# Half 1's second inverse sums behind unit 0's scaled rows, a filter in two transfers, and three smaller moves

### What does this kernel compute?

```python
def _L0_attn_ref(x, t):
    L = 2 * n
    xf = jnp.fft.rfft(x, n=L, axis=1)
    tf = jnp.fft.rfft(t, n=L, axis=0)
    y = jnp.fft.irfft(xf * tf[None], n=L, axis=1)[:, :n, :]
...
def _L0_ffn_ref(x, w_shared_in, w_shared_out, w1_shared, w2, w_gate, gate_bias):
    shared_out = _swiglu(fx @ w_shared_in) @ w_shared_out
    probs = jax.nn.softmax(fx @ w_gate + gate_bias, axis=-1)
    top_val, top_idx = jax.lax.top_k(probs, K)          # K = 2 of 8 experts
    hid = _swiglu(fx @ w1_shared)
    for e in range(E):
        routed_out = routed_out + wdense[:, e:e + 1] * (hid @ w2[e])
...
    x = _layernorm(x + _L0_attn_ref(x, L0_attn_t))
    x = _layernorm(x + _L0_ffn_ref(x, ...))
    x = _layernorm(x + _L1_attn_ref(x, ...))
    x = _layernorm(x + _L1_ffn_ref(x, ...))
```

### Which lines change?

- The filter's 512 taps come in two transfers of two 128-row blocks each, with a semaphore each; VectorE's first difference waits for the first alone. The host's layout follows.
- VectorE does `scale_rows(0)` before `inverse_transform(1, 1)`, not after.
- TensorE does inverse block 2 of half 1 before `hidden_routed(0)`, and `turn_gates(0)` is no longer between its halves. ScalarE's `keep_inverse(1, 2)` goes ahead of `silu(0, 1)`, and `copy_gates(0)` ahead of `table_products(3)`.
- In unit slot 3, ScalarE copies the transposed channels of group 6 before `normalise(2)`, not after it; group 7 stays behind.

```diff
+T_PARTS = [[0, 3], [1, 2]]
...
-            sp.dma_start(t_in, d["L0_attn_t"]).then_inc(t_loaded, 16)
+            for part in range(2):
+                source = d["L0_attn_t"][P * 2 * P * part:P * 2 * P * (part + 1)].rearrange("(p n c) -> p n c", p=P, c=P)
+                sp.dma_start(t_in[:, T_PARTS[part][0]:T_PARTS[part][1] + 1:T_PARTS[part][1] - T_PARTS[part][0]], source).then_inc(t_loaded[part], 16)
             load_fwd(sp, 0)
...
             transform_block(1, "i", 1)
+            transform_block(1, "i", 2)
             hidden_routed(0)
-            transform_block(1, "i", 2, lambda: turn_gates(0))
+            turn_gates(0)
             transform_block(1, "i", 3)
...
                 if n in NEXT_TURN:
                     factor_products(1)
+                for k in TURN_SLOT.get(n, ())[:1]:
+                    copy_channels(1, k)
                 if n:
                     normalise(n - 1)
...
-                for k in TURN_SLOT.get(n, ()):
+                for k in TURN_SLOT.get(n, ())[1:]:
                     copy_channels(1, k)
...
             keep_inverse(1, 1)
+            keep_inverse(1, 2)
             silu(0, 1)
+            copy_gates(0)
             table_products(3)
-            copy_gates(0)
-            keep_inverse(1, 2)
             table_products(4)
...
                 if piece == 0:
-                    dve.wait_ge(t_loaded, 16)
+                    dve.wait_ge(t_loaded[0], 16)
                     ts_(t0[0:1, :], t0[0:1, :], 1.0, None, ADD).then_inc(dve_t, 1)
                     dve.wait_ge(dve_t, after(T_DVE, "delta"))
                     tt(U[:, 3, 0, :], t0, t2, SUB).then_inc(dve_t, 1)
+                    dve.wait_ge(t_loaded[1], 16)
                     tt(U[:, 3, 1, :], t1, t3, SUB).then_inc(dve_t, 1)
...
             inverse_transform(1, 0)
+            scale_rows(0, {})
             inverse_transform(1, 1)
-            scale_rows(0, {})
             hidden(1, 0)
```

More of the change, by code:

```diff
@@ L333, in build @@
         x_loaded = [[sem(f"x_loaded{h}_{n}") for n in range(len(X_PARTS))] for h in range(2)]
-        t_loaded, param_loaded = sem("t_loaded"), sem("param_loaded")
+        t_loaded, param_loaded = [sem(f"t_loaded{part}") for part in range(2)], sem("param_loaded")
         fwd_loaded = [sem(f"fwd_loaded{i}") for i in range(3)]
@@ L1752, in laid_out @@
     if name == "L0_attn_t":
-        return value.reshape(TAPS // P, P, P)[T_ORDER].transpose(1, 0, 2)
+        t = value.reshape(TAPS // P, P, P)[T_ORDER].transpose(1, 0, 2)
+        return np.concatenate([t[:, part].reshape(-1) for part in T_PARTS])
     return value
```

### What did one profiled run look like?

How to read it: one execution, slowest core, us unless ns; L and a number is a source line. 1 busy time by engine, 2 the same in 40 slices (tenths; PEclk the granted TensorE clock), 3 DMA queues, 4 the chain that set the end, 5 groups by cost and what they waited for, 6 DMA issues and landing times.

```text
span 276.5 us, 5355 instructions
## 1 busy us (share of the span) xinstructions
PE 267.7 (97%) x1811; PEld 223.5 (81%) x1811; DVE 221.2 (80%) x471; ACT 175.0 (63%) x618; POOL 162.5 (59%) x239
## 2 busy tenths in 40 slices
PE   8899999989999999989999999999999999999993
PEld 8898888758688786968887888787969696977993
DVE  4999999897987869897997899689968575965811
ACT  2439477767538869678857795779667765441333
POOL 4989966972898765647795579557953120110112
PEclk9999999999999999999999999999999999999998
DMA  6981000004995000770193039104920592099102
GB/s 203 399 229 39 1 2 0 0 0 160 426 416 229 0 2 1 297 316 0 62 420 136 2 135 418 62 0 154 417 84 0 204 397 90 5 396 286 44 2 73
DMA packets 14874, 42.23 MB, mean 153 GB/s; under 512 B 1792, under 2 KB 9600, under 8 KB 10752
## 3 DMA queue, kind: packets, MB, share of 16 engines
q1 hardware_dynamic: 14560, 41.83, 39.9%
q10 hardware_dynamic: 288, 0.07, 0.1%
HBM read 39.53 MB, written 2.36 MB: 152 GB/s over the span
## 4 chain that ended last, share of the span: by engine, by line
PE 83%; DVE 6%; ACT 3%; DMA 2%; POOL 2%; issue 1%; SPq 1%; POOLq 0%; DVEq 0%
PE ps L661 37%; PE ps L530 12%; PE ps L603 9%; PE ps L634 5%; PE ps L657 5%; PE ps L647 4%; PE ps L558 4%; PE ps L540 2%; DMA third<-in_fwd 2%; DVE third L1633 2%; PE ps L580 1%; PE ps L567 1%; PE ps L489 1%; PE ps L588 1%; DVE second L1668 1%
## 5 line engine op out<-in xcount | busy, mean ns | idle before, releaser
L661 PE MATMUL ps<-w_out,third 128*128 128x128 f32 x704 | 89.6, 275 | 0.1
L661 PEld LDWEIGHTS ps<-w_out,third 128*128 128x128 f32 x704 | 83.9, 192 | 0.4 <-DVE third L1633 0.3
L1633 DVE TENSOR_TENSOR third<-ps,first 128x512 f32<-128x512 f32 x88 | 54.1, 680 | 3.2 <-DMA first<-gates 3.0
L893 ACT ACTIVATE first<-ps 128x512 f32<-128x512 f32 x32 | 19.2, 600 | 26.0 <-PE ps L603 15.1
L1243 POOL TENSOR_TENSOR ve<-ssq,eps 128x4 f32<-128x4 f32 x15 | 3.0, 199 | 49.9 <-ACT xy L925 49.8
L603 PE MATMUL ps<-xT,w_sin 128*128 128x512 f32 (+1 forms) x76 | 30.9, 534 | 0.0
L661 PE MATMUL ps<-w_out,second 128*128 128x128 f32 x192 | 26.7, 275 | 0.0
L657 PEld LDWEIGHTS ps<-w_out,first 128*128 128x128 f32 x128 | 20.5, 191 | 6.7 <-issue 6.7
L657 PE MATMUL ps<-w_out,first 128*128 128x128 f32 x128 | 24.7, 275 | 0.0
L661 PEld LDWEIGHTS ps<-w_out,second 128*128 128x128 f32 x192 | 24.0, 192 | 0.0
L933 ACT ACTIVATE xy<-ps,rs 128x128 f32<-128x128 f32 x60 | 17.1, 373 | 9.5 <-POOL rs L1247 9.5
(11 more groups left out here) (245 smaller groups left out, 610.0 us busy)
## 6 DMA issues: line engine op xcount, KB each, us to landing
first<-gates SPq DMA_DIRECT2D x32, 1024.0 KB, 8.0
out<-xy SPq DMA_DIRECT2D x7, 256.0 KB, 5.5
xy<-in_L_attn_x SPq DMA_DIRECT2D x2, 512.0 KB, 7.1
w_out<-in_L_ffn_w SPq DMA_DIRECT2D x2, 512.0 KB
third<-in_inv SPq DMA_DIRECT2D x1, 896.0 KB, 8.1
xy<-in_L_attn_x SPq DMA_DIRECT2D x2, 384.0 KB, 7.6
third<-in_fwd SPq DMA_DIRECT2D x2, 256.0 KB, 4.6
third<-in_fwd SPq DMA_DIRECT2D x1, 384.0 KB, 6.7
```

The costliest lines, as they stand in the source:

```text
L661: last_ = mm(target[:, at], hs[(EXPERTS * n + e) % 16][:, at], w_out[l][:, 1 + e], start=False, stop=(e == EXPERTS - 1))
L893: run(sil[kind], gate_ps[:], ACT.Silu).then_inc(silu_done, 1)
L1633: tt(hs[(EXPERTS * n + e) % 16], rows[:], wbc[n % 2][:, e], MUL).then_inc(scaled, 1)
```

### How long did it take before?

| | before |
|---|---|
| time, median of 3 runs | 278.73 us (278.55 to 278.97) |
| profiled execution, its own time | 278.46 us |
| its span | 276.5 us |
| granted TensorE clock, mean | 0.996 |
| TensorE (PE) busy | 267.7 us, 97% |
| VectorE (DVE) busy | 221.2 us, 80% |
| ScalarE (ACT) busy | 175.0 us, 63% |
| GpSimd (POOL) busy | 162.5 us, 59% |

### What did the forecast say?

TensorE is busy 97% of the span, so time goes only where a wait reaches it. Sum: 278.7 + 4.8 (scaled rows) - 1.3 (copies) + 0.1 (filter), inverse block 0, = 282.3 us, range 280.2 to 284.0.

### What happened to the run time?

Run time went up by 1.6%.

| | before | after |
|---|---|---|
| time, median | 278.85 us (4 runs, 278.55 to 281.95) | 284.51 us (4 runs, 282.16 to 287.42) |
| ratio | | 1.0159, 95% interval 1.0108 to 1.0211 |
| profiled execution | 278.46 us, span 276.5 | 283.99 us, span 282.0 |
| PE busy | 267.7 us | 269.6 us |

The changed kernel is slower. The ratio is taken without one disturbed run, the 287.42 us, so it does not follow from the medians in the table. By the ratio the kernel is 278.85 x 0.0159 = 4.4 us slower, between 3.0 and 5.9. That puts the time at 283.3 us, 1.0 above the forecast of 282.3.

The account below looks back on a forecast made before the run.

Parts of the forecast that it names:

- main step: VectorE's scaled rows of unit 0 put before half 1's second inverse sums: 4.8 us lost in all.
- Nothing to gain in front: Scaled rows of unit 0 on VectorE: broadcast there only at 69.9 us, so rows first gains 0.2 us at most.
- The chain behind: Inverse sums end near 76.3, GpSimd 5.8 us later, TensorE loses about 2.0, then 4.8 in all by the late root.
- the copy's -1.3 us: ScalarE's copy ahead of a normalise: TensorE's 1.28 us wait for the copy goes, -1.3 us.
- The filter and the block: Filter's extra 0.4 us issue at the start: +0.1 us; TensorE's inverse block fills a 0.86 us wait, lost again: 0.

### Why was the prediction right in its main step, and where it was wrong?

The prediction said 282.3 us, from +4.8 for VectorE's new order, 0 for moving TensorE's inverse block, -1.3 for ScalarE's earlier copy and +0.1 for the filter in two transfers. The kernel came out at a ratio of 1.0159 (1.0108 to 1.0211), about 283.3 us.

**The main cause: VectorE's exchange, alone.** Doing unit 0's scaled rows ahead of half 1's second inverse sums, with nothing else changed, cost 4.4 us (ratio 1.0157, 1.0135 to 1.0180). The whole change with that exchange undone took 279.12 us against 279.36 (-0.9 to +0.6 us). Nothing else in the change has a loss that shows.

**Nothing to gain in front.** The forecast was that the scaled rows could start no earlier, since the broadcast of the gates lands only near 69.9 us. So it was: with the rows put first, VectorE waited 3.07 us for that transfer. It began them 4.57 us after the broadcast's issue, and 4.95 us with the exchange alone, against 4.85 before. By the clock that was 71.65 and 71.48 us instead of 70.09, since these launches started later and their write of the gates took longer. The inverse sums had been work that filled a wait. The page "DMA: Bandwidth & Descriptors" of the Trainium skill, in its section on the anatomy of one DMA, fits a fixed 2.0 us for each transfer (on the GpSimd path) beside its bytes, and says that most of it is the receipt of the last write. This case's broadcast has two such transfers in a row: the 64 KB write of the gates took 1.6 us from issue to landing, and the first 1 MB part of the broadcast at least 4.7. The order of magnitude agrees, though these transfers go by SyncE's queue and the whole write took less than 2.0 us; no run here splits the time into its parts.

**The chain behind was read rightly.** The forecast was: inverse sums done near 76.3 instead of 70.2, GpSimd 5.8 us later, ScalarE's table products then ahead of the silu of unit 2 (2.0 us on TensorE), and the late root in all 4.8 us by the silu of unit 3. In the trace of the exchange alone, counted from the start of the scaled rows, GpSimd's first sum came 6.0 us later, the silu of unit 2 2.0 us later and that of unit 3 4.5 us later. The measured 4.4 is 0.4 under the 4.8, and the timelines show where the term was too big. The 5.8 us that the forecast took for ScalarE's work behind the root (from 88.18 to 94.00) held 0.70 us in which the silu only waited for TensorE. A late root uses that wait up first: with the exchange alone the normalise began at 94.87 and the silu 5.0 us behind it. So GpSimd's delay of 6.0 us, less 0.8 us between the root's end and the normalise and less 0.7 us before the silu, makes 4.5. (The sum of the forecast itself, 93.2 and 5.8, gives 99.0 and not 98.8.) "PSUM — Partial Sum Buffer" of the Trainium skill, in its section on engine and sequencer instructions, calls the queues of ScalarE, VectorE and GpSimd strict FIFO. The trace agrees: in the changed kernel ScalarE's table products began at 84.39 after a wait of 4.27 us, and the silu of unit 2 behind them started at 86.00, although TensorE had made its input and waited 1.73 us for it.

**That GpSimd carries it was shown, not only read.** With GpSimd's inverse sums cut to 8 of 256 columns (the rest of the sum left out), the kernel took 279.20 us, against 279.04 for the kernel before. With the same cut and VectorE's exchange it took 279.42 (-0.9 to +1.1 us against the kernel before). VectorE was as late as with the exchange alone, its sums reaching GpSimd at 77.96 against 78.01 us, and the loss was 0.2 us instead of 4.4. ScalarE, too, waited for VectorE directly: 6.24 us here, and 5.96 with the exchange at full sums. VectorE's lateness as such cost next to nothing. What cost was that GpSimd had 12 sums and the tables to do between that input and the root, with 0.8 us of slack at their end (root done at 87.36, the normalise that needs it at 88.18).

**The step that failed: the copy's -1.3 us.** Copying one group's channels ahead of a normalise was to save 1.3 us. The gain was taken as the whole of TensorE's wait of 1.28 us behind the copy. That wait did go: the transposes began 1.47 us earlier when everything but VectorE's exchange was in. But the routed gate of unit 5, half a slot on, began only 0.47 us earlier. From the routed up product of unit 4 to that gate TensorE took 14.92 to 14.94 us in the five profiles without the earlier copy, and 14.70, 14.48 and 14.28 in the three with it. That is a gain of 0.2 to 0.6 us. ScalarE's means and squares stood in between, and they began no earlier (121.59 against 121.62 us): they wait for VectorE's tokens, which come behind the scaled rows of unit 4, and for those VectorE waits for another broadcast (1.38 us before, 1.41 with everything but the exchange). TensorE got a new wait of 0.59 us for the logits. The term should have been about -0.4. By time alone it stays open: the copy alone measured -0.7 us with an interval of -1.7 to +0.3. The three small parts together measured -0.2 us (-0.9 to +0.6) where -1.2 had been forecast.

**The filter and the block.** The filter alone measured +0.2 us (-0.4 to +0.8) against +0.1. Its reason was a little off: the second transfer put the next issue back by 0.93 us, not 0.4. In the profiled launch of the changed kernel the third filter block was 1.52 us late, and I first took that for the split. Two other launches with the split were 0.22 us late there, and launches without it spread from 0 to 0.85. The late one had waited for the first part of the forward matrices, which ScalarE had at 7.48 us, against 5.07 and 5.40 in the other two with the split and 4.11 to 4.26 without it. So the split takes about 1 us of slack from that part, and why it came 2 us later again in one launch stays open. The inverse block, done ahead of the routed product, filled TensorE's wait of 0.86 us for a silu, and the scaled rows of unit 0 still began at 69.98 instead of 70.09: 0 as forecast, since the transfer of the gates ends that stretch.

**The sum.** With 4.4 for the exchange and -0.2 for the rest it is 4.2 us, against 4.4 measured and 3.6 forecast. Two errors of 0.4 and 1.0 us partly cancelled: the exchange was put too high, the gain of the others too high too. That the total came within 1.0 us is in part luck.

### What carries over to other kernels?

Before you put the work that TensorE needs first at the head of an engine's list, see what that work waits for. If it is a transfer, the work now in front of it is free, and taking it away starts nothing earlier. Then follow the input of the next engine: being late there costs the delay less every slack on the way to the next thing that TensorE needs. Here that was 6.0 us less 0.8 and 0.7, and it was paid even though the engine is busy only 59% of the span. A wait that a change removes is worth only the distance to the next engine's finish behind it; look half a slot on for what ends last there.

### What did the runs show that I had not expected?

The start of a launch is not steady. TensorE's third filter block began between 9.97 and 10.82 us in five profiled launches of kernels with an identical start, where it waited for the second part of the forward matrices, and at 10.19, 10.19 and 11.49 in the three with the split filter, where the last had waited for their first part. From there TensorE runs without a gap to about 53 us, so a late start is still there at that point. A difference of one profiled launch at the start is no evidence for a change there.

The 64 KB write of the gates was not steady either: from its issue to the issue of the broadcast behind it 1.57 us passed before (63.67 to 65.24) and in two of the other profiles, and 2.06 us with the exchange alone (64.47 to 66.53). In the four others it was 2.10 to 2.43 us, in kernels with and without the exchange. No run shows what decides between the two.
